# Two attention layers on eight cores: reordering the work between the layers

## The diff under test

- The batch mean is made from a scaled sum (`z_mean`) ahead of the second moment, in its own PSUM bank, and the batch shift is computed on GpSimd instead of VectorE.
- Residuals and statistics of the four pieces are interleaved instead of done in pairs.
- The group variance comes from one matmul over mean and mean square. Before, a second matmul averaged the squared deviations of the channel means. The scale and shift of the group norm move from GpSimd to VectorE; the power stays.
- TensorE's order from `fold(1)` on was: `fold(2)`, two group averages, all bias sums. Now it is: half of the bias sums, one group average, `fold(2)`, the other half of the bias sums, eight matmuls whose result nobody reads (`keep_warm`), and then the projection.
- ScalarE takes the second fold after the first half of the normalised input, and VectorE splits it after that half. Each piece of the normalised input is split right after it is made. It goes to the place of the input image (`x_raw`) and not to that of the tokens, which now still hold weights.

```diff
 QUAD, QUADS = 32, P // 32
 WARM_UP = 12
+WARM_LAYER = 8
 Z_SLOTS = 10
 SLOTS = (3, 2)
...
         z_turned = v[:, (OWN + 1) % 2, :, :].rearrange("p t c -> p (t c)")\
             .rearrange("p (s k n) -> p s k n", s=2, k=KC)
-        h_raw = tok[:, :, :].rearrange("p t c -> p (t c)").rearrange("p (k n) -> p k n", k=KC)
+        h_raw = x_raw
         wqk_loaded, dist_loaded, dist_rest_loaded, w_loaded, par_loaded = (
...
                 last.then_inc(fold_pe, 1)
-            def fold_biases():
+            def fold_t_bias():
                 pe.wait_ge(par_loaded, 16)
...
                         mm(s_ps[1][:, 0, c:c + 1], qkv_raw[:, KC + o, rows(c)],
                            bias_par[:, 0, o:o + 1], o == 0, o == KC - 1)
+
+            def fold_out_bias():
                 for o in range(KC):
                     for j in range(KC):
...
                 last.then_inc(gram_times_w, 1)
-                pe.wait_ge(gram_summed, 1)
+                pe.wait_ge(gram_summed, 2)
                 for o in range(KC):
                     for k in range(KC):
-                        mm(m_ps[:, 0, KC + o:KC + o + 1], w0_whole[:, k, rows(o)],
-                           z_sum[:, k:k + 1], k == 0, k == KC - 1)
+                        last = mm(m_ps[:, 0, KC + o:KC + o + 1], w0_whole[:, k, rows(o)],
+                                  z_mean[:, k:k + 1], k == 0, k == KC - 1)
+                last.then_inc(means, 1)
             def batch_moments():
                 pe.wait_ge(gram_weighed, 1)
                 for o in range(KC):
                     for j in range(KC):
-                        last = mm(m_ps[:, 0, o:o + 1], gram_w[:, j, rows(o)], gram_mean[:, :],
+                        last = mm(m_ps[:, 1, o:o + 1], gram_w[:, j, rows(o)], gram_mean[:, :],
                                   j == 0, j == KC - 1)
                 last.then_inc(moments, 1)
             pe.wait_ge(mean_set, 1)
-            for _ in range(WARM_UP):
-                mm(s_ps[0][:, 0, 0:P], token_mean[:, :], token_mean[:, :], True, True)
+            def keep_warm(times):
+                for _ in range(times):
+                    mm(s_ps[0][:, 0, 0:P], token_mean[:, :], token_mean[:, :], True, True)
+
+            keep_warm(WARM_UP)
             pe.wait_ge(wqk_loaded, 16)
             for h in range(2):
...
             own_values(1)
             fold(1)
-            fold(2)
-
-
-            def group_averages(part):
-                if part == 0:
-                    pe.wait_ge(gn_agg, 1)
-                    mm(m_ps[:, 0, 0:2 * KC], group_mean,
-                       gn_mv[:, :, :].rearrange("p k s -> p (k s)"), True, True).then_inc(gn_pe, 1)
-                else:
-                    pe.wait_ge(gn_sq, 1)
-                    mm(m_ps[:, 1, 0:KC], group_mean, gn_dev[:, 1, :], True, True).then_inc(gn_pe, 1)
+            fold_t_bias()
+
+
+            def group_averages():
+
+                pe.wait_ge(gn_sq, 2)
+                mm(m_ps[:, 0, 0:2 * KC], group_mean,
+                   gn_mv[:, :, :].rearrange("p k s -> p (k s)"), True, True).then_inc(gn_pe, 1)
             def bank_of(group):
...
                 elif group == 0:
                     pe.wait_ge(gn_var, 1)
+                    pe.wait_ge(fold_dve, 2)
                 elif group == 2:
                     pe.wait_ge(fold_dve, 3)
                 return (m_ps, a_ps)[group // 2 % 2][:, group % 2, :]
             def project_t(h):
-                pe.wait_ge(fold_dve, 2)
                 banks = [bank_of(T_GROUP[h] + c) for c in range(KC)]
                 for k in range(KC):
...
                 last.then_inc(turned, 1)
-            group_averages(0)
-            group_averages(1)
-            fold_biases()
+            group_averages()
+            fold(2)
+            fold_out_bias()
+            keep_warm(WARM_LAYER)
             project_t(0)
             project_v(0)
...
             def relu(k, h):
-                act.wait_ge(bn_step, 4)
+                act.wait_ge(bn_shifted, 2)
                 act.wait_ge(res_done, KC * h + k + 1)
                 nc.scalar.activation(u[:, k, half(h)], u[:, k, half(h)], ACT.Relu,
...
                     relu(k, h)
             take_fold(1)
-            take_fold(2)
             act.wait_ge(gn_step, 4)
             for h in range(2):
+                if h == 1:
+                    take_fold(2)
                 for k in range(KC):
                     nc.scalar.activation(in_hi[:, k, half(h)], u[:, k, half(h)], ACT.Identity,
...
             nc.vector.tensor_tensor(z_sum[:, :], gram[:, :, HI_SUM], gram[:, :, LO_SUM], ALU.add)\
                 .then_inc(gram_summed, 1)
+            dve.wait_ge(gram_summed, 1)
+            nc.vector.tensor_scalar(z_mean[:, :], z_sum[:, :], 1.0 / COUNT, None, ALU.mult)\
+                .then_inc(gram_summed, 1)
             dve.wait_ge(gram_times_w, 1)
             nc.vector.tensor_tensor(gram_w[:, :, :], a_ps[:, :, 0:C], w0_whole[:, :, :], ALU.mult)\
                 .then_inc(gram_weighed, 1)
-            dve.wait_ge(moments, 1)
-            nc.vector.tensor_scalar(bn_mean[:, :], m_ps[:, 0, KC:2 * KC], 1.0 / COUNT, None, ALU.mult)\
-                .then_inc(bn_step, 1)
+            dve.wait_ge(means, 1)
+            nc.vector.tensor_copy(bn_mean[:, :], m_ps[:, 0, KC:2 * KC]).then_inc(bn_step, 1)
             dve.wait_ge(bn_step, 1)
             nc.vector.tensor_tensor(bn_sq[:, :], bn_mean[:, :], bn_mean[:, :], ALU.mult)\
                 .then_inc(bn_var, 1)
             dve.wait_ge(bn_var, 1)
-            nc.vector.tensor_tensor(bn_dev[:, :], m_ps[:, 0, 0:KC], bn_sq[:, :], ALU.subtract)\
+            dve.wait_ge(moments, 1)
+            nc.vector.tensor_tensor(bn_dev[:, :], m_ps[:, 1, 0:KC], bn_sq[:, :], ALU.subtract)\
                 .then_inc(bn_var, 1)
             dve.wait_ge(bn_var, 2)
...
                 .then_inc(bn_step, 1)
             dve.wait_ge(bn_step, 2)
-            nc.vector.tensor_tensor(bn_shift[:, 0, :], bn_mean[:, :], bn_scale[:, :], ALU.mult)\
-                .then_inc(bn_step, 1)
-            dve.wait_ge(bn_step, 3)
-            nc.vector.tensor_tensor(bn_shift[:, 1, :], bn_par[:, 1, :], bn_shift[:, 0, :],
-                                    ALU.subtract).then_inc(bn_step, 1)
-
-
-            for h in range(2):
-                for k in range(KC):
-                    dve.wait_ge(own_u, KC * h + k + 1)
-                    nc.vector.scalar_tensor_tensor(u[:, k, half(h)], s_ps[1 - h][:, k, :],
-                                                   bn_scale[:, k:k + 1], x_raw[:, k, half(h)],
-                                                   ALU.mult, ALU.add).then_inc(res_done, 1)
-                for k in range(KC):
-                    dve.wait_ge(relu_done, KC * h + k + 1)
-                    nc.vector.bn_stats(gn_parts[:, k, h, :], u[:, k, half(h)]).then_inc(gn_added, 1)
+
+            def add_residual(h, k):
+                dve.wait_ge(own_u, KC * h + k + 1)
+                nc.vector.scalar_tensor_tensor(u[:, k, half(h)], s_ps[1 - h][:, k, :],
+                                               bn_scale[:, k:k + 1], x_raw[:, k, half(h)],
+                                               ALU.mult, ALU.add).then_inc(res_done, 1)
+
+            def add_stats(h, k):
+                dve.wait_ge(relu_done, KC * h + k + 1)
+                nc.vector.bn_stats(gn_parts[:, k, h, :], u[:, k, half(h)]).then_inc(gn_added, 1)
+
+            add_residual(0, 0)
+            add_residual(0, 1)
+            add_stats(0, 0)
+            add_residual(1, 0)
+            add_stats(0, 1)
+            add_residual(1, 1)
+            add_stats(1, 0)
+            add_stats(1, 1)
             dve.wait_ge(gn_added, 2 * KC)
             for k in range(KC):
                 last = nc.vector.bn_aggr(gn_mv[:, k, :],
                                          gn_parts[:, k, :, :].rearrange("p n s -> p (n s)"))
             last.then_inc(gn_agg, 1)
-            group_ps = m_ps[:, 0, 0:2 * KC].rearrange("p (k s) -> p k s", k=KC)
+            dve.wait_ge(gn_agg, 1)
+            nc.vector.tensor_tensor(gn_dev[:, 0, :], gn_mv[:, :, 0], gn_mv[:, :, 0], ALU.mult)\
+                .then_inc(gn_sq, 1)
+            dve.wait_ge(gn_sq, 1)
+            nc.vector.tensor_tensor(gn_mv[:, :, 1], gn_mv[:, :, 1], gn_dev[:, 0, :], ALU.add)\
+                .then_inc(gn_sq, 1)
+            split_fold(1)
+
             dve.wait_ge(gn_pe, 1)
-            nc.vector.tensor_tensor(gn_dev[:, 0, :], gn_mv[:, :, 0], group_ps[:, :, 0], ALU.subtract)\
-                .then_inc(gn_sub, 1)
-            dve.wait_ge(gn_sub, 1)
-            nc.vector.tensor_tensor(gn_dev[:, 1, :], gn_dev[:, 0, :], gn_dev[:, 0, :], ALU.mult)\
-                .then_inc(gn_sq, 1)
-            nc.vector.tensor_copy(gn_g[:, :, 0], group_ps[:, :, 0]).then_inc(gn_sub, 1)
-            nc.vector.tensor_scalar(gn_g[:, :, 1], group_ps[:, :, 1], EPS, None, ALU.add)\
-                .then_inc(gn_sub, 1)
-            dve.wait_ge(gn_sub, 3)
-            dve.wait_ge(gn_pe, 2)
```

(51 more changed lines are left out.)

## The program it belongs to

```python
# layer 0, x is 8 x 256 x 32 x 32, all 8 images give the batch statistics
v = einsum('oc,bcn->bno', Wv, xf); q = einsum('ic,bcn->bni', Wq, xf); k = einsum('ic,bcn->bin', Wk, xf)
relation = softmax(einsum('bni,bim->bnm', q, k) / dist, axis=-1)
u = einsum('oc,bchw->bohw', Wu, relation @ v)
mean = mean(u, axis=(0, 2, 3)); var = var(u, axis=(0, 2, 3))
x = relu((u - mean) * rsqrt(var + 1e-5) * bn_gamma + bn_beta + x)
# layer 1
xg = x.reshape(B, 32, C // 32, H, W)
h = (xg - xg.mean(axis=(2, 3, 4))) * rsqrt(xg.var(axis=(2, 3, 4)) + 1e-5) * gn_w + gn_b
q, k, v = split(qkv_w @ h + qkv_b, 3)
attn = softmax(einsum('bcn,bcm->bnm', q, k) * C ** -0.5, axis=-1)
out = x + proj_w @ einsum('bcm,bnm->bcn', v, attn) + proj_b
```

## Where the time went without the edit

| what | value |
| --- | --- |
| time, median of 3 runs (lowest to highest) | 423.62 us (422.19 to 424.69) |
| profiled execution: time | 421.67 us |
| profiled execution: span of the slowest core, core 0 | 419.9 us |
| spans of the other cores | 413.8 to 418.8 us |
| PE busy | 396.5 us, 94% |
| DVE busy | 330.7 us, 79% |
| ACT busy | 270.2 us, 64% |
| POOL busy | 248.4 us, 59% |

### Profiler output for the unedited kernel

How to read it: one execution, slowest core, us unless ns; L and a number is a source line. 1 busy time by engine, 2 the same in 40 slices (tenths; PEclk the granted TensorE clock), 3 DMA queues, 4 the chain that set the end, 5 groups by cost and what they waited for, 6 DMA issues and landing times.

```text
span 419.9 us, 7323 instructions; the slowest of 8 cores (413.8 to 419.9 us)
## 1 busy us (share of the span) xinstructions
PE 396.5 (94%) x2638; PEld 355.6 (85%) x2638; DVE 330.7 (79%) x527; ACT 270.2 (64%) x454; POOL 248.4 (59%) x145
## 2 busy tenths in 40 slices
PE   6697799999999999999999999999999997999995
PEld 4356779988997999899889979999999986888984
DVE  1299799988979899699889969999882366577983
ACT  2375896788578868767777877697665334335641
POOL 0365899696679678776958877698555001011421
PEclk9699899999999999999999999999999996999999
DMA  7939758857864885487568545856752000034443
GB/s 180 282 83 282 193 131 259 214 116 177 222 189 102 246 218 139 121 253 192 130 194 224 147 112 146 225 117 145 213 130 68 2 0 0 2 82 99 104 106 112
DMA packets 52531, 62.55 MB, mean 149 GB/s; under 512 B 5584, under 2 KB 45648, under 8 KB 52048
## 3 DMA queue, kind: packets, MB, share of 16 engines
q1 hardware_dynamic: 51952, 61.04, 56.3%
q10 hardware_dynamic: 544, 1.05, 0.8%
HBM read 19.60 MB, written 1.05 MB: 49 GB/s over the span
## 4 chain that ended last, share of the span: by engine, by line
PE 82%; DVE 7%; DMA 5%; ACT 2%; issue 2%; SPq 2%; POOL 1%; ACTq 0%; DVEq 0%
PE a_ps L349 45%; PE s_ps L349 18%; PE m_ps L349 17%; DMA x_raw<-x_dram 2%; DMA pt<-turned 2%; DVE turned L826 2%; SPq L297 1%; DVE neg_max L1002 1%; DVE pt_lo L836 1%; PE s_ps L479 1%; ACT pexp L755 1%; DVE pexp L813 1%; POOL in_lo L1058 1%; ACT kt L645 1%; DVE kt L989 0%
## 5 line engine op out<-in xcount | busy, mean ns | idle before, releaser
L1058 POOL TENSOR_TENSOR pt_lo<-pt,pt_hi 128x1024 fp32r<-128x1024 f32 (+2 forms) x51 | 115.6, 2267 | 94.8 <-ACT pt_hi L645 94.4
L826 DVE STREAM_TRANSPOSE turned<-pexp 128x1024 f32<-128x1024 f32 x72 | 149.2, 2073 | 3.7 <-ACT pexp L755 3.7
L349 PE MATMUL a_ps<-v,pt_hi 128*128 128x256 f32 x752 | 137.5, 283 | 3.3 <-POOL pt_lo L1058 2.6
L349 PEld LDWEIGHTS a_ps<-v,pt_hi 128*128 128x128 f32 x752 | 118.2, 190 | 7.5 <-POOL pt_lo L1058 3.5
L349 PE MATMUL a_ps<-v,pt_lo 128*128 128x256 f32 x376 | 106.2, 282 | 0.0
L684 ACT ACTIVATE pexp<-pexp,neg_max 128x1024 f32<-128x1024 f32 x64 | 73.5, 1149 | 37.7 <-DVE neg_max L818 37.6
L813 DVE CUSTOM_DVE_ANT_0 pexp<-s_ps,fixed 128x1024 f32<-128x1024 f32 x64 | 78.0, 1218 | 18.1 <-PE s_ps L349 18.0
L349 PE MATMUL s_ps<-kt,qs 128*128 128x512 f32 x256 | 77.2, 425 | 2.9 <-ACT kt L645 2.5
L645 ACT ACTIVATE pt_hi<-pt 128x1024 fp32r<-128x1024 f32 (+4 forms) x59 | 54.4, 935 | 28.3 <-DMA pt<-turned 25.9
L349 PEld LDWEIGHTS a_ps<-v,pt_lo 128*128 128x128 f32 x376 | 71.7, 191 | 0.0
L349 PE MATMUL a_ps<-v,in_hi 128*128 128x256 f32 x336 | 62.7, 287 | 2.8 <-POOL in_lo L1058 2.8
(11 more groups left out here) (125 smaller groups left out, 466.7 us busy)
## 6 DMA issues: line engine op xcount, KB each, us to landing
pt<-turned SPq DMA_DIRECT2D x288, 128.0 KB, 2.7
tok<-x_tok_dram SPq DMA_DIRECT2D x15, 512.0 KB, 6.4
x_raw<-x_dram SPq DMA_DIRECT2D x14, 512.0 KB, 4.7
kt<-kt SPq DMA_DIRECT2D x7, 512.0 KB, 4.9
x_raw<-x_dram ACTq DMA_DIRECT2D x2, 512.0 KB, 7.7
tok<-qkv_w_dram SPq DMA_DIRECT2D x1, 768.0 KB, 5.0
out_dram<-u SPq DMA_DIRECT2D x3, 256.0 KB, 2.9
fixed<-consts_dram SPq DMA_DIRECT2D x1, 576.0 KB, 13.5
```

Source lines behind the costliest of these rows:

```text
L349: return nc.tensor.matmul(o, a, b, start=start, stop=stop)
L826: nc.vector.transpose(turned_32[:, slot, :, :, :].rearrange("p q a c -> p a q c"), pexp[:, n % 2, :].rearrange("p (a r q) -> p a q r", a=N ...
L1058: nc.gpsimd.tensor_tensor(by_quadrants(pt_lo, layer, n, part), by_chunks(layer, n, part), by_quadrants(pt_hi, layer, n, part).bitcast(F32) ...
```

## On the chip

Change in run time: -0.66%.

The changed kernel took 0.9934 of the time before (95% interval 0.9910 to 0.9958), which is 2.8 us less of 424 us (1.8 to 3.8). The medians are 423.12 us and 424.36 us, of 21 runs each; they count every execution, also seven of the changed kernel in which the cores of one die or both ran at a lower clock (432 to 464 us), and the ratio leaves such executions out; the median of the other 14 is 421.12 us.

A forecast was written before the change was run, and what follows sets the result against it. It took one serial chain through TensorE, VectorE and GpSimd up to the projection as the bound; 0.5 us from an earlier start and 2.3 us from the clock gave 2.8 us, 423.6 to 420.8 us, range 418.9 to 423.2 us.

The forecast's parts named there:

- the two terms of the sum: First projection of the second layer: 0.5 us from its earlier start, 2.3 us from the clock holding; sum 2.8 us.
- The clock would hold, for 2.3 us: First projection of layer two: twelve wide matmuls at full clock, 2.79 us instead of 5.12 us at 0.50.
- The moved fold and the warm-ups fill the gap: TensorE before the projection: both fill the stretch of one-column matmuls and idle wait, so the clock should hold; 2.3 us.
- Little in front of the projection, 0.5 us: Ahead of the first projection: it starts near 350.8 instead of 351.38, with its data there near 350.4; 0.5 us.
- The shorter group chain: Group statistics ahead of the projection: 0.6 us saved before 349.51, helping the data arrive near 350.4.
- Splitting each piece as soon as it is made: Normalised input: splitting each piece as it comes, with the shorter group chain, has the projection's data there near 350.4.
- its eight warm-ups, priced at 1.6 us: TensorE right before the projection: eight warm-up matmuls at full clock take about 1.6 us, an estimate.
- The batch chain gains on VectorE, but the residuals then wait for TensorE's matmuls of the core's own image: Batch statistics: VectorE gains about 0.6 us, but residuals wait for TensorE's values until 343.05; aggregate stays near 345.6.
- The way to slower: Sparse bias sums let the clock fall near 349; warm-ups take 3.0 us, projection starts near 352.3, still slow: 424.4 us.

## Afterwards

### Why the prediction was right, and which term of it was off

The change made the kernel faster by 2.8 us (ratio 0.9934, 0.9910 to 0.9958), and the forecast was 2.8 us, 423.6 to 420.8 us. That the two agree to the tenth is chance: the interval goes from 1.8 to 3.8 us, and one of the two terms of the sum came out at half its size. The median after, 423.12 us, lies only just inside the range of 418.9 to 423.2 us. What follows compares the stretch between the layers, from the first matmul of the gram matrix with the weights to the first row maximum of the second layer, on all eight cores of one execution of each kernel.

**The main cause is the clock of TensorE in the first projection of the second layer.** Before, the twelve wide matmuls of that projection took 5.14 us in the median of eight cores, at a granted clock of 0.50; after, 2.88 us on every core at 1.00. That is 2.26 us of the 2.57 us by which the stretch between the layers became shorter (28.53 to 25.96 us). On single cores the projection had taken 4.20 to 5.26 us before, by how much of it lay at the low clock. The mean granted clock of the whole kernel, over all cores of all the executions from which the ratios are made, points the same way: 0.985 with the change, and 0.986 for it without its warm-ups against 0.978 for the kernel before in the same set of executions.

- *The clock would hold, for 2.3 us.* Right, with 2.26 us. Before, TensorE ran only one- to four-column matmuls or nothing for 4.60 us ahead of the projection, and the clock fell on all eight cores. The change cuts this into 1.61 and 0.65 us, and it fell on none.
- *The moved fold and the warm-ups fill the gap.* Right together, but their shares were not told. With the warm-ups taken out of the changed kernel (pauses of 1.61 and 2.14 us) the clock still held on seven cores of eight, the stretch was 25.66 us, and the time 0.9945 of before (0.9909 to 0.9981). With the warm-ups alone in the old order (2.59 us) it fell on six of eight, and the time was 0.9987 of before (0.9954 to 1.0019). With TensorE's order alone, old chains and no warm-ups (2.11 and 1.82 us), it held on four of eight, with a stretch of 25.8 to 25.9 us there and 27.4 to 27.8 us on the others. So in the traced executions the moved fold has the largest share of its own, and with the shorter chains it does nearly all: four cores, then seven. The shares are not settled beyond that. Over ten executions each, the mean granted clock of the kernel rose by 0.003 with the warm-ups alone, 0.003 with the chains alone, 0.002 with the order alone, and 0.007 with order and chains together, each against the kernel before in the same set; and of the single parts none changed the whole time measurably. What the warm-ups add to order and chains is not shown.
- *Little in front of the projection, 0.5 us.* The direction was right and the size was off: this is the step that missed. The projection starts 5.38 us after the aggregate of the statistics, and 5.63 before, 0.25 us less, and the aggregate itself comes 0.04 us sooner. The data was forecast 4.76 us after the aggregate; with no warm-ups the projection started when its data was there, at 5.09 us. The shorter group chain brought its 0.54 us (3.33 us from the aggregate to the first normalised piece, 3.87 before; 0.6 forecast). Splitting each piece as soon as it is made was to bring another 0.4 us and brought nothing: the first low part waits for the high part and starts 0.92 us behind it, as it did on seven of eight cores before; the forecast was read from the eighth, where it was 1.04 us. And TensorE comes later than the data: its eight warm-ups, priced at 1.6 us, occupy 1.78 us (352.43 to 354.21). The price was drawn from twelve such matmuls at the start of the kernel, which took 4.53 us; the last ten of their 24 records start 0.11 us apart and those ahead of them mostly 0.21 us, so they were slow in part only. And the group average in front of the moved fold starts 0.72 us after the aggregate, where about 0.56 had been assumed. Sixteen warm-ups instead of eight made the stretch 1.79 us longer, so TensorE's own queue sets the start.
- *The batch chain gains on VectorE, but the residuals then wait for TensorE's matmuls of the core's own image.* Right. The first residual starts 5.45 us after the start of the stretch, 5.90 before (0.6 us had been forecast for the chain), but the aggregate came 11.95 us after the start of the stretch before and 11.91 after: the last residual starts at 346.51 us, when the 24 matmuls that it needs, 5.72 us long, have ended at 346.48 us.
- *The shorter chains alone* had no clock term in the forecast. Alone, in the old order, they brought the projection forward by 0.48 us and the time to 0.9981 (0.9953 to 1.0009); the clock fell on all eight cores. Cores with an equally slow projection compared, the stretch was 0.3 to 0.5 us shorter. The median, 27.28 us, flatters them: five cores had a projection of 4.1 to 4.4 us, as two had before, and no run shows that the chains cause this.
- *The way to slower*, that the clock falls during the one-column sums and the warm-ups then run at half clock, did not happen in the changed kernel, but is real: with the warm-ups alone, in the old order, the clock fell during the one-column sums on two cores, where the eight warm-ups then took 3.76 us against 3.0 us forecast and the stretch was 29.2 to 29.3 us, longer than before; on four more cores it fell during the warm-ups.

The Trainium skill, "TensorE: Matmul & The Clock Gate", section "What's actually happening", says that the gate looks at the activity of the array in windows that run free of the kernel, so that the moment of a change varies. This case's traces agree: the same queue with the same pauses of 1.61 and 2.14 us kept the clock on seven cores and lost it on one. The same page of the Trainium skill, in its section "HAM oscillation — how this bites in real kernels", tells of a thin matmul whose bursts are parted by waits for transfers, and of a loop reordered so that they follow each other. The traced executions here agree with such a reordering: the real fold moved into the pause gave a stretch of 26.62 us in the median, dummy matmuls behind the pause 27.65 us, and the kernel before has 28.53 us.

The last part of the kernel, from the first row maximum on, took 57.7 us in the median before and 58.1 after, with 56.7 to 59.2 us on single cores, though the diff touches nothing there. The clock has a part in this too: in the traced execution of the changed kernel it stood at 0.50 once more some 7 to 8.5 us before the end on five cores (from 406.0 us on core 0), and these took 58.05 to 58.44 us, the other three 56.7 to 56.9. Before, one core had such a fall, the one with 59.2 us; the seven others, 56.8 to 58.0 us, had none, so their spread stays unexplained. Whether the change shifts these late falls stays open, as no run was made for it. The lone effect of the one-pass variance, apart from the other chain changes, was not measured.

### What to carry to other kernels

When a short serial chain leaves TensorE with tiny matmuls or nothing for some microseconds, look at the granted clock of the work behind it before shortening the chain: here the shorter chain started the projection 0.5 us sooner, and the halved clock in it cost 2.3 us. Look for real wide work (here a weight fold) that can move into the middle of the pause, shorten the pause as well, since here neither alone held the clock on all cores, and check which buffers tie it to its old place. Use dummy matmuls only for the rest of the pause, and end them when the data arrives: here they cost 0.3 us on seven cores, and may save the eighth. Judge by all cores, since one core that falls can set the time of the slowest, and look at the two kinds of core apart, as a median of eight cores jumps when one of them changes sides.

### What the runs showed of the hardware

- Matmuls of one to four columns did not hold the clock, although the profile counts TensorE as busy with them. In the kernel before, 4.60 us of these and of waiting had brought it to 0.50 on all eight cores when the projection began, and on core 0 it fell at 349.1 us, with the 16 records of one-column matmuls (347.48 to 349.52 us) still running. Busy time of TensorE there, count, and granted clock:

```profile
348.00:349.00 1.00, 1.00 (x11) 1.00 0.00 0
349.00:350.00 1.00, 0.52 (x4) 0.57 0.00 0
```

- Whether the clock falls is not decided by the length of the pause alone: with the same pauses it fell on some cores and held on others. The cores that fell, in one execution each, were 8, 8, 8, 6, 4, 1 and 0 of eight where the longest pause was 4.60, 4.06, 3.54, 2.59, 2.11, 2.14 and 1.61 us; the 3.54 us came with a second of 0.80, the 2.11 us with one of 1.82, the 2.14 us with one of 1.61, and the 1.61 us with one of 0.65.
- The fall can come late: on the core that fell with pauses of 1.61 and 2.14 us, the first four wide matmuls behind the pause still ran at full clock (0.39 to 0.47 us each in the records) and the next took 0.59 and 0.63 us. With TensorE's order alone it fell on two cores inside the moved fold, 1.0 and 1.1 us after its start.
- With the clock held, a stretch of some 26 us over five engines repeats within 0.03 us on all eight cores (25.95 to 25.98 us). Nearly all of the spread before, 27.55 to 28.85 us, was the clock: the projection alone spread over 4.20 to 5.26 us.
